# Layer norm between two graph networks: reciprocals with nodes on partitions, variance by TensorE columns, first table inside the norm's pipeline

**Profile.** The page is one execution under the profiler, slowest core; times in us unless marked ns, Lnnn a source line. Parts: engine busy times, 40 slices in busy tenths (PEclk is TensorE's granted clock), DMA queues, the critical chain, the costliest instruction groups (busy, mean ns, idle before and its releaser), DMA issues.

```text
span 4002.1 us, 100845 instructions
## 1 busy us (share of the span) xinstructions
PE 3330.2 (83%) x22515; PEld 2781.0 (69%) x22515; DVE 2945.3 (74%) x8830; ACT 1702.2 (43%) x3949; POOL 2750.0 (69%) x3022
## 2 busy tenths in 40 slices
PE   6899995999978888788888788888788887888885
PEld 4889895999766666566666566666566665666663
DVE  3566667788857777777777677777677777677786
ACT  3344443555424444434444344444344444344444
POOL 1777773677557777667777577777577776677774
PEclk8899997999889999899999899999899999999997
DMA  4899993999445555445555355555355554455553
GB/s 132 292 300 309 303 310 124 305 330 329 160 122 157 157 155 155 121 151 157 157 157 157 117 158 158 157 157 158 115 157 157 157 157 123 150 156 157 157 157 97
DMA packets 392919, 718.87 MB, mean 180 GB/s; under 512 B 69166, under 2 KB 205308, under 8 KB 392713
## 3 DMA queue, kind: packets, MB, share of 16 engines
q0 software_dynamic: 120992, 330.73, 28.8%
q1 hardware_dynamic: 241065, 304.71, 24.7%
q10 hardware_dynamic: 30784, 82.59, 5.3%
HBM read 609.56 MB, written 108.20 MB: 179 GB/s over the span
## 4 chain that ended last, share of the span: by engine, by line
DMA 24%; POOL 12%; DVE 11%; issue 10%; PE 8%; DVEq 4%; ACT 2%; ACTq 0%; POOLq 0%
DMA xg<-gcn_table,src_idx 24%; POOL xg L1137 12%; DVE ring_a L1283 5%; PE ps L1172 3%; PE ps L1155 3%; DVE sums_den L1300 2%; DVEq L203 2%; PE ps L1163 2%; DVE S L1274 1%; ACT ring_b L1207 1%; DVE sums_den L1326 1%; PE ps L1181 1%; DVEq L1300 0%; DVEq L1274 0%; ACT xg L1222 0%
## 5 line engine op out<-in xcount | busy, mean ns | idle before, releaser
L1137 POOL DMA_INDIRECT xg<-gcn_table,src_idx x2080 | 1976.6, 950 | 713.2 <-issue 428.9
L1172 PEld LDWEIGHTS ps<-S,ring_b 128*128 128x128 f32 x8320 | 1153.8, 192 | 903.4 <-ACT ring_b L1207 546.3
L1207 ACT ACTIVATE ring_b<-ring_a,dinv_src 128x256 f32<-128x256 f32 x2080 | 1056.4, 508 | 1621.7 <-DVE ring_a L1283 1620.8
L1172 PE MATMUL ps<-S,ring_b 128*128 128x128 f32 x8320 | 1386.4, 290 | 421.5 <-ACT ring_b L1207 328.2
L1163 PE MATMUL ps<-conv,attr_in 128*128 128x256 f32 x4160 | 1252.9, 384 | 2.6 <-DVE bwd_max L1260 2.6
L1283 DVE TENSOR_TENSOR ring_a<-ps,xg 128x256 f32<-128x256 f32 x2080 | 875.9, 421 | 300.2 <-DMA xg<-gcn_table,src_idx 279.5
L1300 DVE TENSOR_TENSOR sums_den<-sums_den,ps 128x256 f32 x2080 | 860.3, 414 | 187.1 <-PE ps L1172 178.1
L1163 PEld LDWEIGHTS ps<-conv,attr_in 128*128 128x128 f32 x4160 | 637.4, 193 | 5.4 <-DVE bwd_max L1260 4.6
L1274 DVE TENSOR_SCALAR S<-iota_f,dst_rel 128x128 f32<-128x128 f32 x2080 | 632.2, 304 | 5.3 <-PE ps L1172 0.2
L793 POOL TENSOR_TENSOR xg<-xg,ex_rows 128x256 f32<-128x256 f32 x416 | 243.2, 616 | 132.7 <-DMA xg<-x_l_stash 116.0
L561 PE MATMUL ps<-conv,sums_den 128*128 128x128 f32 x1664 | 316.5, 286 | 0.0
(11 more groups left out here) (199 smaller groups left out, 3111.3 us busy)
## 6 DMA issues: line engine op xcount, KB each, us to landing
attr_in<-attr_T SPq DMA_DIRECT2D x520, 256.0 KB, 2.9
sums_den<-xr_table SPq DMA_DIRECT2D x416, 128.0 KB
xg<-x_l_stash SPq DMA_DIRECT2D x104, 512.0 KB, 5.5
xg<-gcn_table,src_idx POOLq DMA_INDIRECT x2080
x_l_stash<-xg ACTq DMA_DIRECT2D x52, 512.0 KB
x_l_stash<-sums_den ACTq DMA_DIRECT2D x52, 512.0 KB
attr_T<-attr_out ACTq DMA_DIRECT2D x104, 256.0 KB, 5.1
attr_in<-in_edge_attr SPq DMA_DIRECT2D x78, 256.0 KB, 5.8
```

Of the source, the lines that this page charges most:

```text
L1137: pool.indirect_dma_start(xgd[:, c, :] if l else xg[:, c, :], None, gcn_table if l else gcn0_table, bass.IndirectOffsetOnAxis(ap=src_idx[: ...
L1172: last = nc.tensor.matmul(o[:, a * P:a * P + P], ring_b[:, c % RING, a * P:a * P + P], S[:, c % RING, :], start=True, stop=True)
L1207: nc.scalar.activation(ring_b[:, c % RING, :], ring_a[:, c % RING, :], ACT.Relu, scale=dinv_src[:, ds(k * NC + c, 1)]).then_inc(c_msg, 1)
```

**Timings so far.**

- time, median of 3 runs: 4000.12 us
- time of the profiled execution: 4003.8 us
- its span in the profile: 4002.1 us
- TensorE (PE) busy: 3330.2 us, 83%
- VectorE (DVE) busy: 2945.3 us, 74%
- POOL busy: 2750.0 us, 69%
- ScalarE (ACT) busy: 1702.2 us, 43%
- mean granted TensorE clock: 0.954

**Reference program.**

```python
ex = exp(alpha - amax[dst]); denom = segment_sum(ex, dst)         # 8 heads
out = segment_sum(x_j * (ex / denom[dst])[..., None], dst)         # 3125 x 256
x = layernorm(x + out + bias)                                      # over the 256 features
h = x
for l in range(5):
    xl = h @ W[l] + b[l]
    msg = norm * relu(xl[row] + edge_attr @ We[l] + be[l])
    conv = segment_sum(msg, col) + relu(xl + root[l]) / deg[:, None]
    h = relu_except_last(batchnorm(conv) * gamma[l] + beta[l]) + h
x = layernorm(x + h)
...
```

**Modification.**

- `den` is transposed by 26 TensorE transposes, so that its 8 heads of 3328 nodes lie as 128 x 208; one reciprocal inverts it, 26 transposes bring it back, and ScalarE copies it to its old place.
- The variance is formed with the squares as stationary operand and one column of `mean_w` moving, so that it lies with nodes on partitions: 2 columns per group. Root and reciprocal work on 128 x 2, and TensorE spreads the result over the partitions with a broadcast product.
- VectorE does the last multiplication and writes `hT`; POOL copies `hT` to `x1T`.
- The table tiles of layer 0 follow each group in the same software pipeline (`staggered`, unrolled), and the broadcast of `dinv_n` stands behind the last of them. The two blocks are one, and the memset of `acc` follows POOL's last copy.
- The loads of the second network's weights are in the merged block, ahead of the first edge attributes, with `We` last.

```diff
-                pipelined(pe, [(4, denominators), (2, mean), (1, variance)], JT, 2)
-                for g in range(CG):       # broadcast of dinv_n
...
-                pipelined(pool, [(3, total), (0, normal)], JT, 2)
-                pipelined(act, [(2, square), (1, deviation), (0, keep)], JT, 2)
-                pipelined(dve, [(5, inverse), (4, part), (2, centre), (0, rooted)], JT, 2)
...
+        ln_part_n = ring_c[:].rearrange("p r n -> p (r n)")
+        sd_n, rs_n = ln_part_n[:, 0:NTILE], ln_part_n[:, NTILE:2 * NTILE]
+        rden_n = ln_part_n[:, 2 * NTILE:(2 + H) * NTILE]
+        def staggered(stages):
+            most = max(lead for lead, _ in stages)
+            for n in range(-most, JT):
+                for lead, stage in stages:
+                    if 0 <= n + lead < JT:
+                        stage(n + lead)
...
# POOL
+                        def keep(j):
+                            pool.wait_ge(ln_out, j + 1)
+                            nc.gpsimd.tensor_copy(x1T[:, :, jcols(j)], hT[:, :, jcols(j)])
+                        staggered([(3, total), (0, keep)])
+                        pool.wait_ge(ln_d, JT)
                         nc.gpsimd.memset(acc[:], 0.0).then_inc(acc_zero, UG)
# TensorE
+                for t in range(NTILE):
+                    last = nc.tensor.transpose(ps[6][:, t * H:t * H + H], den[:, t * P:t * P + P], ident[0:H, 0:H])
+                last.then_inc(dn_T, 1)
+                pe.wait_ge(dn_rec, 1)
+                for g in range(CG):
+                    if g >= 4:
+                        pe.wait_ge(dn_copy, g - 3)
+                    for t in range(4 * g, min(4 * g + 4, NTILE)):
+                        last = nc.tensor.transpose(ps[2 + g % 4][0:H, t % 4 * P:t % 4 * P + P],
+                                                   rden_n[:, t * H:t * H + H], ident[:])
+                    last.then_inc(dn_back, 1)
...
+                def variance(j):
+                    pe.wait_ge(ln_sq, j + 1)
+                    if j >= 2:
+                        pe.wait_ge(ln_out, j - 1)
+                    for i in range(2):
+                        for a in range(HALVES):
+                            last = nc.tensor.matmul(ps[4 + j % 2][:, i:i + 1], ring_a[:, 2 * (j % 2) + a, i * P:i * P + P],
+                                                    mean_w[:, 0:1], start=(a == 0), stop=(a == HALVES - 1))
+                    last.then_inc(ln_var, 1)
+                def spread(j):
+                    pe.wait_ge(ln_rs, j + 1)
+                    for i in range(2):
+                        last = nc.tensor.matmul(ps[4 + j % 2][:, JC + i * P:JC + i * P + P],
+                                                rs_n[:, 2 * j + i:2 * j + i + 1].to_broadcast([P, P]), ident[:],
+                                                start=True, stop=True)
+                    last.then_inc(ln_bc, 1)
+                def first_tables(j):
+                    for t in range(2 * j, min(TT, 2 * j + 2)):
+                        pe.wait_ge(ln_out, j + 1)
+                        if t == 0:
+                            pe.wait_ge(lw_in, 64)
+                        if t >= 2:
+                            pe.wait_ge(t_row, of(t - 2))
+                        for a in range(HALVES):
+                            last = nc.tensor.matmul(ps[6 + t % 2][:, 0:D], hT[:, a, t * P:t * P + P],
+                                                    W_all[:, a, :], start=(a == 0), stop=(a == HALVES - 1))
+                        last.then_inc(t_mm, 1)
+                staggered([(5, denominators), (3, mean), (2, variance), (1, spread), (0, first_tables)])
+                pe.wait_ge(t_row, of(TT - 1))
...
# ScalarE
+                for g in range(CG):
+                    act.wait_ge(dn_back, g + 1)
+                    nc.scalar.copy(den[:, cols], ps[2 + g % 4][0:H, 0:cols.stop - cols.start]).then_inc(dn_copy, 1)
+                staggered([(1, square), (0, deviation)])
...
# VectorE
+                dve.wait_ge(dn_T, 1)
+                nc.vector.reciprocal(rden_n, ps[6][:, 0:H * NTILE]).then_inc(dn_rec, 1)
+                def rooted(j):
+                    dve.wait_ge(ln_sd, j + 1)
+                    nc.vector.reciprocal(rs_n[:, 2 * j:2 * j + 2], sd_n[:, 2 * j:2 * j + 2]).then_inc(ln_rs, 1)
+                def normal(j):
+                    dve.wait_ge(ln_bc, j + 1)
+                    nc.vector.tensor_tensor(hT[:, :, jcols(j)], x1T[:, :, jcols(j)],
+                                            ps[4 + j % 2][:, JC:2 * JC].unsqueeze(1).to_broadcast([P, HALVES, JC]),
+                                            ALU.mult).then_inc(ln_out, 1)
+                def first_rows(j):
+                    if j == 0:
+                        dve.wait_ge(lw_in, 64)
+                        link(nc.vector.tensor_tensor(b_rows, b_rows, be_rows, ALU.add))
+                    for t in range(2 * j, min(TT, 2 * j + 2)):
+                        rows(0, t)
+                staggered([(5, part), (3, centre), (2, rooted), (1, normal), (0, first_rows)])
+                dve.wait_ge(bc_copy, CG)
```

More of the change, by code:

```diff
@@ L240, in program @@
         bc_mm, bc_copy = sem("bc_mm"), sem("bc_copy")
-        ln_rden, ln_den, ln_part, ln_z, ln_mean, ln_d, ln_sq, ln_var, ln_sd, ln_rs, ln_out = [
-            ring_sem(n, 2) for n in ("ln_rden", "ln_den", "ln_part", "ln_z", "ln_mean", "ln_d", "ln_sq", "ln_var",
-                                     "ln_sd", "ln_rs", "ln_out")]
+        dn_T, dn_rec, dn_back, dn_copy = [sem(n) for n in ("dn_T", "dn_rec", "dn_back", "dn_copy")]
+        ln_den, ln_part, ln_z, ln_mean, ln_d, ln_sq, ln_var, ln_sd, ln_rs, ln_bc, ln_out = [
+            sem(n) for n in ("ln_den", "ln_part", "ln_z", "ln_mean", "ln_d", "ln_sq", "ln_var", "ln_sd", "ln_rs",
+                             "ln_bc", "ln_out")]
         lw_in = sem("lw_in")
@@ L920, in _ @@
                 pipelined(dve, [(12, weights), (3, onehot), (0, load_bases), (0, add)], NT, TWO)
[L923 to L959, removed]
-                pipelined(pe, [(4, denominators), (2, mean), (1, variance)], JT, 2)
-                for g in range(CG):
[L964 to L985, removed]
-                pipelined(pool, [(3, total), (0, normal)], JT, 2)
[L989 to L1007, removed]
-                pipelined(act, [(2, square), (1, deviation), (0, keep)], JT, 2)
[L1010 to L1041, removed]
-                pipelined(dve, [(5, inverse), (4, part), (2, centre), (0, rooted)], JT, 2)
-                dve.wait_ge(lw_in, 64)
-                nc.vector.tensor_tensor(b_rows, b_rows, be_rows, ALU.add)
@@ L1085, in rows_before, with jcols @@
             return 16 * G * (KT // 2) if c < 2 * NG else 0
+        ln_part_n = ring_c[:].rearrange("p r n -> p (r n)")
[7 more added lines that the diff above has]
+                        stage(n + lead)
+        def jcols(j):
+            return slice(j * JC, j * JC + JC)
         def slot_stores(l, q):
@@ L1099, in load @@
                                      ).then_inc(cat_in[g], 16)
+                sp.dma_start(W_all, W.rearrange("l (h p) n -> p (l h) n", p=P)).then_inc(lw_in, 16)
+                for to, v in ((b_rows, b), (be_rows, be)):
+                    sp.dma_start(to, v.rearrange("(a l) n -> a (l n)", a=1).to_broadcast([P, L * D])).then_inc(lw_in, 16)
+                sp.dma_start(We_all, We.rearrange("l p n -> p l n")).then_inc(lw_in, 16)
                 load(0, 0)
@@ L1122, in _, with total @@
                     if l == 0:
+                        def total(j):
+                            z = acc[:, :, jcols(j)]
+                            pool.wait_ge(ln_part, j + 1)
+                            nc.gpsimd.tensor_tensor(z, z, hT[:, :, jcols(j)], ALU.add).then_inc(ln_z, 1)
+                        def keep(j):
[3 more added lines that the diff above has]
+                        pool.wait_ge(ln_d, JT)
                         nc.gpsimd.memset(acc[:], 0.0).then_inc(acc_zero, UG)
@@ new lines, in denominators, with mean @@
+                def denominators(j):
+                    pe.wait_ge(dn_copy, j // 2 + 1)
+                    if j >= 2:
+                        pe.wait_ge(ln_part, j - 1)
+                    for a in range(HALVES):
+                        last = nc.tensor.matmul(ps[j % 2][:, a * JC:a * JC + JC], head_of[:, a * P:a * P + P],
+                                                den[:, jcols(j)], start=True, stop=True)
+                    last.then_inc(ln_den, 1)
+                def mean(j):
+                    pe.wait_ge(ln_z, j + 1)
+                    if j == 0:
+                        pe.wait_ge(dn_copy, CG)
+                    if j >= 2:
+                        pe.wait_ge(ln_d, j - 1)
+                    for a in range(HALVES):
+                        last = nc.tensor.matmul(ps[2 + j % 2][:, 0:JC], mean_w[:], acc[:, a, jcols(j)],
+                                                start=(a == 0), stop=(a == HALVES - 1))
+                    last.then_inc(ln_mean, 1)
@@ new lines, in _ @@
```

(69 more changed lines are left out.)

**Outcome.** Run time stayed within half a per cent, down by 0.31%.

The changed kernel takes 3989.0 us (median of 6 runs, 3983.09 to 3996.41) against 4001.54 us for the kernel before (6 runs, beside it): ratio 0.9969, 95% interval 0.9955 to 0.9982. That is 12.5 us less, with an interval of about 7 to 18 us. The profiled execution took 3996.41 us.

A forecast was written before the change was run, and what follows sets the result against it. TensorE was to bound the stage before the first gather, which feeds everything behind it: 11 + 68 + 7 + 7 = 93 us against 102, about 9 to 10 us won. Predicted 3990 us, range 3978 to 4002.

The forecast's parts named there:

- the broadcast of dinv: Between old norm and tables: some 10 us, to move behind the tables and overlap with the first gathers.
- a stage of 93 us: From attention sums to first gather: forecast 93 us against 102, won nearly one for one at the kernel's end.
- What stands ahead of the pipeline: New work before the norm's pipeline: 52 transposes with one reciprocal between them, 11 us where 2 us stood.
- The 52 transposes: Ahead of the norm's pipeline on TensorE: some 9.6 us, priced at 5.92 us for 32 instructions.
- Thirteen groups of 5.2 us: Pipeline of norm and tables: TensorE as the limit at estimated full clock, 5.2 us per group, 68 us for 13.
- 7 us of filling the pipeline: Pipeline of norm and tables: filling it adds about 7 us to the groups' 68 us.
- The end, 7 us: Behind the tables: last copy, then POOL's memset of 5.6 us instead of the 2.49 us store; 7 us together.
- denominators and mean: TensorE's terms per group in the norm: two products of 256 columns each, 0.87 us each at full clock.
- the variance: TensorE's term per group in the norm: eight small passes, about 1.2 us.
- VectorE would cease to set the pace: In the norm: VectorE needs at most some 3.4 us per group; TensorE becomes the limit at 5.2 us.
- the strongest way to the other side: In the new pipeline: clock stays near 0.57 to 0.83, TensorE's 68 us become 82 or more, 4005 us; slower given 0.11.

**Why the prediction was right, and what it had not seen.**

**The main cause.** The kernel is 12.5 us faster because the stage between the attention sums and the first gather lasts 90.1 us instead of 102.3, and what follows is fed by that gather. Two parts make up the 12.2 us about evenly. One is the broadcast of dinv, which no longer stands ahead of the last table: put back there, it made the stage 6.1 us longer, and moved alone in the old kernel it saved 5.0 us. The other is the norm, which now takes the tables into its own pipeline at TensorE's pace; with the broadcast put back the stage was 96.2 us, 6.1 under the old one. TensorE was busy 45.32 of 56 us in the old norm, with 21.84 us of tables behind it; in the new pipeline of norm and tables it was busy 77.31 of 77.33 us.

**The sum.** The forecast was 3990 us from a stage of 93 us, and 3989.0 and 90.1 us were measured. Term by term:

- *What stands ahead of the pipeline: 11 us forecast, 8.2 measured* (1047.6 to the first denominators at 1055.84). The 52 transposes had been priced at 9.6 us from broadcast products in a stretch at clock 0.57; they took 1.76 + 4.67 = 6.4 us.
- *Thirteen groups of 5.2 us and 7 us of filling the pipeline: 75 us forecast, 77.3 measured* (1055.84 to the end of the last table product at 1133.17). The size is right by luck in part. There was no filling to wait for, since TensorE was busy 77.31 of these 77.33 us. In its place stood a clock below full: its mean was 0.85, and an estimate from that (0.15 of 77.3 us) puts the loss at some 12 us. A group at full clock does take 5.19 us, but its terms erred both ways: 1.05 us each for denominators and mean where 0.87 was forecast, 0.79 for the variance where 1.2 was.
- *The end, 7 us: 6.4 measured*, from VectorE's last normalisation at 1131.29, while the last tables were still running, to the gather at 1137.70. POOL's memset did become the last thing there: it ended at 1137.55 us, and the last store had landed at 1136.09.

**VectorE would cease to set the pace: right.** It was busy 5.55 of 10 us behind a TensorE that was busy 10. With 22.4 us of denominators' reciprocals given back to VectorE and the transposes gone, the stage took 87.5 us, not more than the 90.1. So of the two reciprocals that the change narrows, that of the denominators is not where the time came from; in the stage its transposes cost 2.6 us more than they save (in the whole time that can't be told). The other reciprocal, of the variance, wasn't put back. An estimate says that one of the two had to go, but not which: with the denominators' back, VectorE was busy 8.33 of 10 us, 4.3 us of a group, and 1.74 us instead of 0.17 for the variance's would make that 5.9, over TensorE's 5.19; with the variance's alone it would be 2.9 + 1.6 = 4.5 us.

**The broadcast of dinv was over-sized.** It was given as some 10 us of the old stage, and is worth 5 to 6. In the old kernel it began under the norm's tail, and at its end it left TensorE at the full clock for the tables: with the broadcast gone from there, the tables began 7.6 us sooner, but at clock 0.50, and took 24.44 us instead of 21.84. At full clock the broadcast takes 5.94 us.

**The clock was named as the risk and came near to being the outcome.** The forecast put the strongest way to the other side as a clock that stays at 0.57 to 0.83, with 4005 us. In the changed kernel the clock was 0.50 from 1060 to 1080 us, and it rose in the round of the first table products, which took 2.98 us where later pairs take 1.73. With the tables in a loop of their own behind the norm it stayed at 0.50 through the norm, a group took 6.56 us, and the kernel took 4015.95 us (ratio 1.0039, interval 1.0026 to 1.0052): slower than the old one. So the forecast rested on something that it had not seen: the tables' place in the pipeline is worth 28.8 us of the stage, and not by filling waits, for TensorE had next to none in either kernel (with the tables behind the norm it was busy 60 of 60 us from 1060 to 1120 us).

That it is the clock was shown by adding work: with the tables apart and their products made a first time inside the pipeline, unread, the stage was some 7 us shorter (111.8 against 118.9) with 50 more products. And what kept the clock down there was the change's own variance, whose products move a single column: widened to 128 columns, with ScalarE reading one of them, the clock came to 1.00 from about 1072 us on, a group took 3.46 us and the stage 92.5 us, 3989.36 us in all. That is some 26 of the 28.8 us. The change thus brought a cost (narrow products, and with them the half clock) and, with the tables, its remedy.

The Trainium skill, page "Trainium Kernel Development and Optimization", section "Performance Expectations", says that matmul busy time is a bad metric for how close a kernel is to roofline, since matmuls are pipelined. The runs here agree that it misleads: TensorE is listed as busy 10.00 of 10 us at clock 0.50 with 35 instructions and at 1.00 with 56 to 60. The busy time of its weight loads doesn't tell the two apart either, 8.31 us and 8.05 to 8.25.

**What stays open.** Why the clock is at 0.50 early in the norm in every variant (1060 to 1080 us in the change, until about 1071 with the wide variance) wasn't isolated. Narrow products can't be all of it: the old kernel has none, and its clock was 0.50 from 1050 to 1060 and from 1080 to 1090 us, with TensorE busy 9.79 of 10 us in the latter:

```profile
1080.00:1090.00 10.00, 9.79 (x21) 6.25 (x21) 9.74 (x10) 3.84 (x7) 5.82 (x6) 0.50 0.00 0
```

An estimate from the granted clock: the 20 us at half clock hold work that would take 10 at full. Wide variance products inside the pipeline with the tables weren't tried, nor was the wide reciprocal of the variance.

**What to carry to other kernels.**

When work goes from VectorE to TensorE, price it at both clocks, and look at what the order of the work does to the clock: here another order of the same work was worth 28.8 us, while 22 us of VectorE time were worth nothing once VectorE had room for them. Read the granted clock of each stretch before you read TensorE's busy share, for it was 10 of 10 in the fast and in the slow variant alike. A narrower product may hardly be cheaper: here the eight instructions of a group's variance took 0.79 us with one column and 0.89 us with 128, both at full clock.

**What the runs showed of the hardware that was not expected.**

- More products made a stage shorter: 118.9 us without, 111.8 us with 50 extra ones of 256 columns, the clock going from 0.50 to 1.00.
- The same two products of 256 columns took 2.00 us at clock 0.50 and 1.06 us at 1.00. The Trainium skill, page "TensorE: Matmul & The Clock Gate", section "Wait — 56ns, not 53.3ns?", gives the distance between matmuls as the columns over 1.2 GHz when cold and over 2.4 GHz plus about 2.5 ns when warm. By this formula of the Trainium skill an estimate of the ratio is 1.95 for 256 columns; the trace's ratio of 1.89 agrees roughly. The formula's lengths don't fit these float32 products: a quarter of 1.06 us, one of the four instructions, is 0.265 us, where the formula gives 0.109.
- The half clock at the start of the norm doesn't hang on the transposes: without any of them it was 0.50 from 1045 to 1070 us as well.
